# Eight y slots, one padding transfer, row tables before tile 0 and adds between scatter columns

## The diff under test

- ScalarE's copies of y go to eight slots in turn instead of four, and its wait for the add that used a slot is for the add eight tiles back.
- The first region of the sorted buffer is padded by one transfer, ahead of the others; the eight per-batch transfers and GpSimd's waits for them go. The big padding of the other regions is cut in four pieces among the later batches.
- One more scatter of the last batch but one moves behind the last batch's slots (`LATE`); the count of landed columns is raised for the first column without a wait on GpSimd (SyncE waits for that column itself), and for the others after one column less.
- The adds of tiles 0 to 3 are issued between scatter columns 3 to 0. Tile 1 waits for earlier adds only where the second tile may hold another expert's rows.
- TensorE and VectorE make the row tables before tile 0; the `lo` splits of the second expert move from the end of attention behind the tables. VectorE inverts the softmax sums after it has written slots, and keeps an intermediate of the normalisation in PSUM. The loads of the fourth expert's weights move behind the loads of three tiles.

```diff
--- before.py
+++ after.py
@@ -48,7 +48,7 @@
     SHARED = 2, 3
     FIXED = 2
     FILL, FILL_LAST = (3, 2), (2, 4)
-    LATE = 6, 6
+    LATE = 6, 7
     assert L == P and H == T
     TOK = NB * D
     REGION = P + TOK
@@ -115,7 +115,7 @@
 
         last_rows = prob[:].rearrange("p a t -> p (a t)")[:, 0:U * RW].rearrange("p (u w) -> p u w", u=U)
 
-        y_sb = ctx_all[:, 0:4, :]
+        y_sb = ctx_all[:, 0:8, :]
         xg = x_all[:, 0:4, :]
         xb = x_all[:, SLOTS:SLOTS + 2, :]
         xw_rows = x_all[:, SLOTS + 2:SLOTS + 4, :].rearrange("p a f -> p (a f)")[:, 0:BLOCKS * (E + 1)]
@@ -292,12 +292,12 @@
                         step(eight, k)
             return turns
 
-        def run_quarters(eng, turns, step):
-
-
-            for k in range(SLOTS):
+        def run_quarters(eng, turns, step, first=SLOTS // 4):
+
+
+            for k in range(4 * first):
                 step(k // 4, k % 4)
-            with eng.Fori(SLOTS // 4, LEAST // 4) as q:
+            with eng.Fori(first, LEAST // 4) as q:
                 for k in range(4):
                     step(q, k)
             with eng.Fori(LEAST // 4, NT // 4) as q:
@@ -356,6 +356,10 @@
             turns = load_turns(eng)
             wait_apart(eng, passed, *((added[i], 16 * turns) for i in range(4)))
 
+        def y_slot(j):
+
+            return (j + 2) % 8
+
         def gu_half(w, h):
 
             return w[:].rearrange("p (s a) k -> p s (a k)", s=2)[:, bass.ds(h, 1), :]
@@ -387,13 +391,6 @@
                 wait_apart(sp, "sp_passed", (S["x2_done"], U * b + U))
                 sp.dma_start(out_v[:, bass.ds(U * b, U), :], x_all[:, bass.ds(U * b, U), :]).then_inc(S["rows_stored"], 16)
 
-
-            def pad_first_region(b):
-
-                if type(b) is not int or b > 0:
-                    sp.wait_ge(S["first_region_padded"], 16 * b)
-                sp.dma_start(x_sorted[bass.ds(P + U * P * b, U * P), :].rearrange("(u p) h -> p u h", p=P),
-                             pad_rows[:].rearrange("p (a h) -> p a h", a=1).to_broadcast([P, U, RW])).then_inc(S["first_region_padded"], 16)
 
             load_batch(0)
             sp.wait_ge(S["batch_loaded"], 32)
@@ -410,17 +407,21 @@
             load_batch(3)
 
             sp.wait_ge(S["const_ready"], 7)
-            pad_first_region(0)
-            sp.dma_start(x_sorted[0:SPARE, :].rearrange("(e r) h -> r e h", e=E)[0:P],
-                         pad_rows[:].rearrange("p (a h) -> p a h", a=1).to_broadcast([P, E, RW])).then_inc(S["pad_zeroed"], 16)
+            sp.dma_start(x_sorted[P:REGION, :].rearrange("(g p) h -> p g h", p=P),
+                         pad_rows[:].rearrange("p (a h) -> p a h", a=1).to_broadcast([P, NG, RW])).then_inc(S["first_region_padded"], 16)
             sp.dma_start(x_sorted[SPARE:SPARE + P, :], pad_rows[:]).then_inc(S["pad_zeroed"], 16)
+
+            def pad_before_regions(b):
+
+                sp.dma_start(x_sorted[0:SPARE, :].rearrange("(e r) h -> r e h", e=E)[0:P, bass.ds(E // (NB - 4) * (b - 4), E // (NB - 4)), :],
+                             pad_rows[:].rearrange("p (a h) -> p a h", a=1).to_broadcast([P, E // (NB - 4), RW])).then_inc(S["pad_zeroed"], 16)
 
             with sp.Fori(4, NB) as b:
                 sp.wait_ge(S["batch_loaded"], 32 * b)
                 sp.wait_ge(S["mv1_ready"], b)
                 load_batch(b)
                 store_rows(b - 4)
-                pad_first_region(b - 3)
+                pad_before_regions(b)
 
             def load_early(e):
 
@@ -433,10 +434,8 @@
 
             with sp.Fori(NB - 4, NB - 2) as b:
                 store_rows(b)
-                pad_first_region(b + 1)
             load_early(2)
             store_rows(NB - 2)
-            pad_first_region(NB - 1)
 
             found_need, need_fixed = (sp.alloc_register(n) for n in ("found_need", "need_fixed"))
             for u in range(U):
@@ -452,11 +451,10 @@
                 load_xw(sp, fixed_rows(k), k, k)
 
             store_rows(NB - 1)
-            load_early(3)
 
             sp.dma_start(out[TOK:TOK + P, :], zero_rows).then_inc(S["rows_stored"], 16)
 
-            sp.wait_ge(S["pad_zeroed"], 32)
+            sp.wait_ge(S["pad_zeroed"], 16 * (NB - 3))
             sp.wait_ge(S["rows_ready"], 1)
             sp.wait_ge(S["rows_stored"], 16 * (NB + 1))
             for u in range(U):
@@ -485,6 +483,8 @@
                     load_xw(sp, rows, i, k)
                     return
                 load_x_part(sp, rows, i, range(HC))
+                if not is_before(eight, k, BLOCKS):
+                    wait_apart(sp, "sp_passed", (added[i], 16 * (SLOTS // 4 * eight + k // 4 - BLOCKS // 4 + 1)))
                 block = (SLOTS * eight + k) % BLOCKS if type(eight) is int else SLOTS * sp.snap((eight + k // SLOTS) & 1, min_val=0, max_val=1) + k % SLOTS
                 load_xw(sp, rows, i, block)
 
@@ -492,6 +492,8 @@
             sp.wait_ge(S["early_ready"], 1)
             for j in range(FIXED, EARLY):
                 load_tile(j // SLOTS, j % SLOTS)
+                if j == FIXED + 3:
+                    load_early(3)
             for k in range(TOPK):
                 sp.wait_ge(last_scattered[k], column_count(k))
             sp.wait_ge(S["tables_ready"], 1)
@@ -547,7 +549,7 @@
             def scatter(b, u, lo, hi):
 
                 if lo == 0:
-                    wait_apart(pool, "pool_passed", (S["first_region_padded"], 16 * b + 16), (S[f"slots_ready{u}"], b + 1), (S[f"xn2_kept{u}"], b + 1))
+                    wait_apart(pool, "pool_passed", (S[f"slots_ready{u}"], b + 1), (S[f"xn2_kept{u}"], b + 1))
                 for k in range(lo, hi):
                     scatter_column(xn2_kept, slots, u, k, S[f"scattered{u}"])
 
@@ -556,13 +558,14 @@
                     scatter(b - 2, 0, 0, TOPK)
                     scatter(b - 2, 1, 0, TOPK)
 
+            pool.wait_ge(S["first_region_padded"], 16)
             with pool.Fori(2, NB - 2) as b:
                 step(b, True, True, True, True, True)
             step(NB - 2, True, True, True, True, False)
             step(NB - 1, True, True, True, False, False)
 
             for u in range(U):
-                wait_apart(pool, "pool_passed", (S["first_region_padded"], 16 * NB), (S[f"slots_ready{u}"], NB - 1), (S["xn2_ready"], U * (NB - 2) + u + 1))
+                wait_apart(pool, "pool_passed", (S[f"slots_ready{u}"], NB - 1), (S["xn2_ready"], U * (NB - 2) + u + 1))
                 for k in reversed(range(LATE[u], TOPK)):
                     scatter_column(late_rows, late_slots, u, k, S[f"scattered{u}"])
 
@@ -580,18 +583,20 @@
 
                 wait_apart(pool, "columns_done", (last_scattered[k], column_count(k)))
 
-            for k in reversed(range(1, TOPK)):
-                scatter_last(k)
-                if k == TOPK - 3:
-                    for u in range(U):
-                        pool.wait_ge(S[f"scattered{u}"], 16 * (TOPK * (NB - 1) - LATE[u]))
-                if k < TOPK - 2:
-                    column_landed(k + 2)
-                if k == TOPK - 3:
-                    pool.sem_inc(S["fixed_rows"], 1)
-
+            scatter_last(7)
+            pool.sem_inc(S["columns_done"], 1)
+            scatter_last(6)
+            scatter_last(5)
+            column_landed(6)
+            scatter_last(4)
+            column_landed(5)
+            for u in range(U):
+                pool.wait_ge(S[f"scattered{u}"], 16 * (TOPK * (NB - 1) - LATE[u]))
+            pool.wait_ge(last_scattered[TOPK - 1], column_count(TOPK - 1))
+            pool.sem_inc(S["fixed_rows"], 1)
+            scatter_last(3)
+            column_landed(4)
             pool.wait_ge(S["tables_ready"], 1)
-
             pool.wait_ge(S["rows_stored"], 16 * (NB + 1))
             first_reg = pool.alloc_register("first")
 
@@ -603,25 +608,29 @@
 
                     wait_apart(pool, "pool_passed", *((added[n], 16 * q + 16 * (n < i)) for n in range(4)))
 
-                if type(sixteen) is int and k < FIXED:
-                    others_added()
-                else:
+                wait_apart(pool, "pool_passed", (added[i], 16 * q))
+
+                if j if type(j) is int else True:
                     pool.reg_load(first_reg, first_tile[0:1, bass.ds(j, 1)])
                     with pool.If(pool.snap(first_reg, min_val=0, max_val=1) > 0):
                         others_added()
                 wait_apart(pool, "pool_passed", (S["y_evac"], j + 1))
                 pool.indirect_dma_start(out=out, out_offset=bass.IndirectOffsetOnAxis(ap=xw[:, k, E:E + 1].bitcast(I32), axis=0),
-                                        in_=y_sb[:, i, :], in_offset=None, compute_op=ALU.add).then_inc(added[i], 16)
+                                        in_=y_sb[:, y_slot(k), :], in_offset=None, compute_op=ALU.add).then_inc(added[i], 16)
 
             turns = load_turns(pool)
             add_tile(0, 0)
+            scatter_last(2)
+            column_landed(3)
+            add_tile(0, 1)
+            scatter_last(1)
```

(66 more changed lines are left out.)

## The computation

```python
def _layernorm(x, axis=-1, eps=1e-05): ...   # mean and variance over the last axis

def _L0_xattn_ref(input1, input2, ...):        # LATENT 128, T 512
    theta_x = jnp.einsum('ld,bdt->btl', theta_w, input2) + theta_b
    phi_x = jnp.einsum('ld,bdt->blt', phi_w, input1) + phi_b[:, None]
    p = jax.nn.softmax(jnp.einsum('btl,bls->bts', theta_x, phi_x), axis=-1)
    g_x = jnp.einsum('ld,bdt->btl', g_w, input1) + g_b
    t_x = jnp.einsum('bts,bsl->blt', p, g_x)
    mu = jnp.mean(t_x, axis=(1, 2), keepdims=True)
    var = jnp.var(t_x, axis=(1, 2), keepdims=True)
    h = jax.nn.relu((t_x - mu) * jax.lax.rsqrt(var + LN_EPS) * ln_gamma + ln_beta)
    return jnp.einsum('ol,blt->bot', out_w, h) + out_b[None, :, None] + input2

def _L0_ffn_ref(x, gate_w, w_gate, w_up, w_down):   # E 32 experts, top 8, H 512, I 192
    routing_weights = jax.nn.softmax(xt @ gate_w.T, axis=-1)
    top_w, top_idx = jax.lax.top_k(routing_weights, TOP_K)
    full_w = jnp.zeros_like(routing_weights).at[rows, top_idx].set(top_w)
    full_w = full_w / jnp.clip(full_w.sum(axis=-1, keepdims=True), 1e-09, None)
    g = jax.nn.silu(jnp.einsum('th,ehi->eti', xt, w_gate))
    u = jnp.einsum('th,ehi->eti', xt, w_up)
    y = jnp.einsum('eti,eih->eth', g * u, w_down)
    return jnp.einsum('eth,te->th', y, full_w)

x = x + _L0_xattn_ref(_layernorm(x), ctx_2048, ...)   # x: 8 x 256 x 512, float32
x = x + _L0_ffn_ref(_layernorm(x), ...)               # on 2048 tokens
```

## Where the time went without the edit

| what | value |
|---|---|
| time, median of 3 runs | 754.75 us (754.29 to 756.29) |
| the profiled execution's own time | 759.12 us |
| its span in the trace | 757.4 us |
| TensorE, VectorE, ScalarE, GpSimd busy | 93%, 75%, 57%, 50% of the span |
| 180 to 200 us | TensorE 13.09 us busy, granted clock 0.85 |
| 200 to 220 us | TensorE 14.69 us busy, granted clock 0.59 |
| 280 to 400 us | TensorE 114.06 us busy, clock 0.97, DMA share 1.00 |
| 400 to 600 us | TensorE 198.79 us busy, clock 1.00, GpSimd 91.42 us (56 adds), DMA share 1.03 |
| 740 to 757 us | TensorE 5.94 us busy, GpSimd 7.98 us |
| adds: GpSimd's fifth, its last | issued at 253.98 us, at 750.26 us |

### Profiler output for the unedited kernel

One profiled execution on the slowest core, in us unless ns is written; L12 is line 12 of the kernel. 1 busy time (PEld: TensorE's weight loads), 2 busy tenths in 40 slices (PEclk: granted clock), 3 DMA queues, 4 the chain that ended last, 5 costly groups with the idle time before them and its releaser, 6 DMA issues.

```text
span 757.4 us, 24103 instructions
## 1 busy us (share of the span) xinstructions
PE 703.8 (93%) x3618; PEld 580.0 (77%) x3619; DVE 566.8 (75%) x1357; ACT 432.0 (57%) x1047; POOL 376.2 (50%) x298
## 2 busy tenths in 40 slices
PE   6999999988679898899999999999999999999993
PEld 5466555555568697899979999899899888878982
DVE  4678878887767586778876878887888788867871
ACT  1765655653225375557556666675666566655662
POOL 2006777777776434444544444434543455344554
PEclk9999999999679999999999999999999999999997
DMA  8997887798888999999999999999999999999996
GB/s 296 357 367 263 292 288 296 265 330 280 303 288 223 195 236 216 202 212 238 207 212 227 220 226 243 230 245 225 230 248 252 225 254 221 245 222 213 207 153 80
DMA packets 176579, 184.29 MB, mean 243 GB/s; under 512 B 36992, under 2 KB 128896, under 8 KB 176544
## 3 DMA queue, kind: packets, MB, share of 16 engines
q0 software_dynamic: 30976, 73.48, 42.7%
q1 hardware_dynamic: 120848, 72.29, 36.8%
q10 hardware_dynamic: 24720, 38.15, 15.6%
HBM read 92.25 MB, written 91.60 MB: 243 GB/s over the span
## 4 chain that ended last, share of the span: by engine, by line
SPq 33%; DMA 21%; issue 19%; PE 9%; POOL 7%; DVE 4%; POOLq 3%; ACT 2%; DVEq 1%; ACTq 1%
SPq L323 18%; DMA out_dram<-ctx_all,x_all 11%; SPq L328 6%; POOL x_sorted L544 5%; SPq L471 4%; SPq L416 3%; DMA x_all<-x_sorted 3%; DMA ctx_all<-in_ctx_dram 2%; POOLq L609 2%; DMA x_sorted<-xn_kept,slots 2%; PE bank L1585 2%; POOL out_dram L613 2%; DMA x_sorted<-pad_rows 2%; PE bank L1575 1%; PE bank L1576 1%
## 5 line engine op out<-in xcount | busy, mean ns | idle before, releaser
L613 POOL DMA_INDIRECT out_dram<-ctx_all,x_all x144 | 239.7, 1665 | 276.5 <-issue 122.8
L1575 PE MATMUL bank<-gu_hi,xT_hi 128*128 x576 | 197.2, 342 | 7.4 <-ACT xT_hi L823 7.3
L1576 PE MATMUL bank<-gu_lo,xT_hi 128*128 x576 | 196.9, 342 | 0.0
L836 ACT ACTIVATE ctx_all<-bank 128x512 f32<-128x512 f32 x144 | 85.9, 597 | 118.2 <-issue 67.2
L544 POOL DMA_INDIRECT x_sorted<-xn_kept,slots x96 | 101.0, 1052 | 88.5 <-DMA x_sorted<-pad_rows 55.8
L1585 PE MATMUL bank<-gu_hi,xT_lo 128*128 x576 | 138.2, 362 | 0.0
L1575 PEld LDWEIGHTS bank<-gu_hi,xT_hi 128*128 128x128 f32 x576 | 110.4, 192 | 17.0 <-issue 10.6
L1208 DVE SCALAR_TENSOR_TENSOR probT<-probT,x_all,bank 128x192 f32<-128x192 f32 x144 | 59.5, 414 | 84.7 <-ACT probT L841 78.4
L1576 PEld LDWEIGHTS bank<-gu_lo,xT_hi 128*128 128x128 f32 x576 | 110.3, 192 | 5.4
L1193 DVE STREAM_TRANSPOSE x_all<-x_all 128x512 f32<-128x512 f32 x146 | 103.8, 711 | 13.1 <-DMA x_all<-x_sorted 8.8
L1198 DVE TENSOR_TENSOR xT_lo<-x_all,xT_hi 128x512 fp32r<-128x512 f32 x146 | 100.2, 686 | 1.8 <-ACT xT_hi L823 1.4
(11 more groups left out here) (225 smaller groups left out, 1093.0 us busy)
## 6 DMA issues: line engine op xcount, KB each, us to landing
x_all<-x_sorted SPq DMA_DIRECT2D x580, 64.0 KB
gu_raw<-in_w_gate_up_dram ACTq DMA_DIRECT2D x28, 768.0 KB
down_raw<-in_w_down_dram ACTq DMA_DIRECT2D x28, 512.0 KB
x_sorted<-pad_rows SPq DMA_DIRECT2D x1, 8720.0 KB, 31.9
x_sorted<-pad_rows SPq DMA_DIRECT2D x8, 545.0 KB
x_all<-in_x_dram SPq DMA_DIRECT2D x8, 512.0 KB, 4.8
ctx_all<-in_ctx_dram SPq DMA_DIRECT2D x8, 512.0 KB, 6.6
out_dram<-x_all SPq DMA_DIRECT2D x8, 512.0 KB, 6.2
```

The lines of the kernel that those rows point to most:

```text
L613: pool.indirect_dma_start(out=out, out_offset=bass.IndirectOffsetOnAxis(ap=xw[:, k, E:E + 1].bitcast(I32), axis=0), in_=y_sb[:, i, :], in_ ...
L836: act_e.activation(y_sb[:, i, :], bank[6 + i % 2][:], ACT.Copy).then_inc(S["y_evac"], 1)
L1575: pe.matmul(out_gu, xT_hi[:, s, c * P:(c + 1) * P], gate_up(gu_hi, c), start=(c == 0), stop=False)
L1576: pe.matmul(out_gu, xT_hi[:, s, c * P:(c + 1) * P], gate_up(gu_lo, c), start=False, stop=False)
```

## On the chip

The edit cost 1.9% of the run time.

The changed kernel took 768.9 us (median of 10 runs, 765.0 to 773.9) against 755.7 us (751.6 to 757.4) for the kernel before: a ratio of 1.0186, interval 1.0156 to 1.0217. It is 13 us slower; 739 was forecast. The profiled execution took 769.9 us, its span is 768.2.

A forecast was written before the change was run, and what follows sets the result against it. The prediction held TensorE and GpSimd nearly level in the tile stage, with GpSimd the bound late in the kernel. About 8 us from the start and 8 us from the slots made 16 us: 739 us, between 727 and 750.

The forecast's parts named there:

- the choice of what bounds the tile stage: Tile stage: TensorE (busy 198.8 of 200 us) and GpSimd nearly level; late in the kernel GpSimd is the bound.
- The slots as a gain of 5 to 8 us: Tile stage: more slots remove ScalarE's 39.0 us of waiting, most returns as GpSimd's own chain; 5 to 8 us gained.
- the sum: Whole kernel: about 8 us from an earlier start and 8 us from more slots, 16 us.
- The start as a gain of 8 us: Start of tiles: the fifth add comes about 8 us earlier, with adds between columns and no wait between the first two.
- splits out of VectorE's way: Before the row tables: two splits of the second expert's weights leave VectorE's way, 1.66 us for the larger.
- no wait for padding at the first scatter: Attention: GpSimd's first scatter no longer stands behind the old padding, a 55.8 us wait; may give 2 us more.
- The tables came sooner: Start of tiles: tables before tile 0 and an unwaited first column cut TensorE's 5.3 us third-tile wait by about 4 us.
- The rival that the prediction named: Longer queues with full DMA engines stretch landings by 1 us over some 30 experts: 30 us back, 766 us; slower 0.04.

## Review

### Why the prediction was wrong

The prediction called the kernel faster, 739 us between 727 and 750. It measured 768.9 us, slower by 1.86% (1.56 to 2.17).

**The main cause.** With eight y slots a tile's gates and token numbers must stay in their block until the add has used them, so the change puts a wait into SyncE's loop of row loads. The wait has nothing to wait for, but its instructions stand in the queue that paces the tile stage. Put alone into the kernel before, with four slots, it made 769.3 us out of 755.8, 13.5 us (interval 9 to 20), as much as the whole change lost. Eight slots with it took 765.6 us; with another guard and without it they took 757.0 us, the same as before within 0.45%. SyncE issues five transfers per tile, and TensorE needs 3.47 us for a tile. From one tile to the next SyncE took 3.19 us at its shortest and 3.62 in the mean from 260 to 740 us, and in the whole tile stage of the kernel before it waited only 3.5 us for a free row buffer: its queue was full. With the wait put in alone the two figures are 3.27 and 3.74 us. The wait stands in 128 of the 144 tiles. Its instructions and the gaps before them add up to 14.6 us of SyncE's queue from 260 to 740 us in that kernel's trace, 0.11 us a tile, against 13.5 us in the time and 12 between the tile stages of the two profiled executions (third tile's first matmul to last matmul, 530.9 and 542.8 us).

From the third tile's gate load to the last one SyncE took 528.9 to 537.0 us in all six kernels that have the wait, and 516.4 to 520.4 in all three that have not. In the changed kernel these loads began 5.0 us later than before (214.0 against 209.0 us) and took 10.7 us longer (531.1 against 520.4). Counted from the third tile's first matmul its stage grew by only 2.8 us (530.9 to 533.7), because that tile started 9 us late and SyncE had then already loaded ahead.

The Trainium skill, in "DMA: Bandwidth & Descriptors" under Issuing engines are not separate DMA queues, says that issuing from several engines only saves the sequencer's time to initiate transfers, which is usually small relative to the transfer itself. In this trace the issuing side decided all the same: 1.9 us for four part loads with the register work between them, 0.4 for the gates and 1 us of further register work per tile stand in one sequencer, so a tenth of a microsecond more was the loss.

**The step that failed: the choice of what bounds the tile stage.** The prediction put TensorE and GpSimd level, left SyncE out, and so put the new wait in SyncE's loop at nothing. The page before already had SyncE's queue as the largest share of the chain that ended last (33%, the row loads of L323 alone 18%), and landings of adds at 11%. TensorE was indeed near its own pace there, busy for 198.8 of 200 us; but SyncE ran level with it, and with the wait put in alone TensorE was busy for 192.5 us of the same stretch. GpSimd was not the bound: in the changed kernel it waited 121.2 us for y, against 93.3 before.

**The slots as a gain of 5 to 8 us**, entered in the sum as 8. The sum's own figures gave little room for it: 16 us for the 4.5 tiles of an expert are 3.56 us a tile for GpSimd, not the 3.5 that was written, and the kernel before took 3.57 from one add to the next. The waits fell as meant, and that was worth nothing. ScalarE's wait for slots fell from 39.0 to 16.3 us (to 15.1 without SyncE's wait), and the time of eight slots without that wait is 757.0 against 755.8. So the 39.0 us were mostly time that ScalarE had to spare; its idle time put to issue rose from 67.2 to 102.6 us in that kernel, and the runs do not tell whether register work for the slot took back a small gain.

**The start as a gain of 8 us**, from splits out of VectorE's way, tables before tile 0 and no wait for padding at the first scatter. It was a loss of 9 us: the third tile began at 226.3 instead of 217.3 us, and the fifth add left at 266.7 instead of 254.0. Two things, neither in the sum, did this.

- The padding was seen only as a wait at GpSimd's first scatter. That wait ended at 60.6 us before, and the first scatter came at 61.8 us in the changed kernel all the same. The cost went the other way: the 8.7 MB of the other regions, once written before any scatter, now go out in pieces of 2.18 MB while GpSimd scatters. VectorE waited up to 4.8 us for scatters to land, two steps of attention took 26.8 and 25.6 us instead of 22, and the last batch was counted 6.8 us later. With the padding alone undone it was counted at 194.9 us, 0.3 us from the kernel before. The time of that kernel, 767.2 us, does not show the 6.5 us in full; why its tile stage was then 540 us long, with 537.0 us of SyncE's loads, is not settled.
- The lo splits of the second expert's weights were to leave VectorE's way to the tables. Their 1.66 us in the chain looked like that, but there was little to gain: in the kernel before TensorE ended the last batch's logits at 192.6 us and VectorE took them up at 193.4 us, right behind the splits. In the changed kernel, without them, VectorE waited 3.4 us for these logits; the granted clock over them was 0.55, near the lower level of 1.2 GHz, and 1.00 before, so they took 3.35 instead of 1.97 us. TensorE had idled for 1.28 us shortly ahead of them, and for 1.01 us in the kernel before; no run shows why the clock fell. Behind the tables they stand in front of the third tile's transpose, 1.76 and 1.23 us. With them put back the distance from the last batch's mask to the third tile fell from 24.9 to 21.4 us.

**What was right.** The tables came sooner: from the last mask to the first table matmul it was 8.5 us and became 4.5. With padding, splits and SyncE's wait undone and all else of the change kept, the third tile started at 214.0 us and the kernel took 751.8 us, 0.36% under the kernel before (0.05 to 0.66%). So the remaining edits gain about 3 to 4 us, and the three losses together are about 17 us. How the 17 us divide among the three is not settled: SyncE's wait costs 13.5 us by itself in the kernel before, but no kernel has it alone taken out of the change; undoing the padding or the splits alone moved the time by less than the runs vary.

The rival that the prediction named, adds whose landings are stretched by longer queues, was given 766 us (30 us on top of 739 are 769). That the time came out near it is luck: in the tile stage GpSimd's waits for landed adds fell from 60.5 to 28.2 us. What did slow landings was the padding, and it slowed scatters in attention.

### What to carry to other kernels

Before moving work or adding a guard, look which sequencer issues the loads of the steady loop and how long one turn of it takes, next to the compute engine's turn: a queue that needs 3.2 us at best and 3.6 in the mean beside an engine's 3.5, and hardly ever waits, has no room for another wait, not even one that is always satisfied. Put the guard on an engine that has time, as here on the copy six tiles back. An engine's long wait total is a gain only if that engine's lateness reaches the end, and a large background transfer belongs where nothing on the way waits for a landing.

### What the hardware showed beyond what was expected

A satisfied semaphore wait with its count-up and the register arithmetic for its value took SyncE 0.11 us a tile (0.08 us more in the shortest cycle, 0.12 in the mean), and 13.5 us of the kernel's time over the 128 tiles that have it. Issuing transfers is only half of SyncE's queue from 260 to 740 us in the kernel before (237 of 473 us, 0.36 us for a part load in the mean); the other half is register work, loads of row numbers and the gaps between instructions. And issuing one padding transfer of 8.7 MB held SyncE's queue for 21.8 us before and for 26.0 us behind the first region's padding; a load of 512 KB issued behind it at 57.4 us let VectorE go on only at 78.6 us.
